# Rotation tables of sine and cosine alone, and a reordered first stretch, in a paged attention kernel

**Trace summary.** How to read it: one execution, slowest core, us unless ns; L and a number is a source line. 1 busy time by engine, 2 the same in 40 slices (tenths; PEclk the granted TensorE clock), 3 DMA queues, 4 the chain that set the end, 5 groups by cost and what they waited for, 6 DMA issues and landing times.

```text
span 2395.8 us, 59098 instructions
## 1 busy us (share of the span) xinstructions
PE 2289.9 (96%) x15361; PEld 2065.5 (86%) x15361; DVE 1822.5 (76%) x5844; ACT 1140.0 (48%) x2725; POOL 1127.6 (47%) x1344
## 2 busy tenths in 40 slices
PE   3599999999999999999999999999999999999996
PEld 2489999999889999999898999999898999999981
DVE  7577877777887787777778777777788777777767
ACT  3254444445554444444554444444555444444445
POOL 6244544454554454445555445444545544544450
PEclk7799999999999999999999999999999999999999
DMA  8887777778887877877888777777787777776753
GB/s 252 276 238 227 222 221 228 216 221 242 239 254 221 235 216 217 229 221 225 250 234 246 226 228 219 216 230 223 232 249 236 220 214 212 208 210 203 223 163 128
DMA packets 723457, 537.31 MB, mean 224 GB/s; under 512 B 78752, under 2 KB 638128, under 8 KB 723248
## 3 DMA queue, kind: packets, MB, share of 16 engines
q1 hardware_dynamic: 538224, 330.11, 46.8%
q0 software_dynamic: 37408, 134.78, 19.0%
q10 hardware_dynamic: 147680, 70.84, 10.5%
HBM read 492.43 MB, written 47.19 MB: 225 GB/s over the span
## 4 chain that ended last, share of the span: by engine, by line
PE 85%; DVE 7%; SPq 2%; ACT 2%; issue 2%; DMA 1%; ACTq 1%; POOL 0%; DVEq 0%; POOLq 0%
PE pF L1247 34%; PE pO L1339 18%; PE pS L1247 15%; PE pPT L1320 9%; PE pO L1340 4%; PE pQ L1292 3%; PE pPN L1321 2%; SPq L355 1%; DVE PB L959 1%; ACT PB L762 1%; ACTq L355 1%; DVE QU L993 0%; DMA TAB<-tabd 0%; DVE PB L1068 0%; DVE PB L974 0%
## 5 line engine op out<-in xcount | busy, mean ns | idle before, releaser
L762 ACT ACTIVATE PB<-PB,BIAS 128x544 f32<-128x544 f32 x512 | 384.4, 751 | 680.4 <-DVE BIAS L959 680.0
L959 DVE CUSTOM_DVE_ANT_0 PB<-pS,MASK 128x544 f32<-128x544 f32 x512 | 369.9, 722 | 340.2 <-PE pS L1247 337.5
L1339 PEld LDWEIGHTS pO<-PTS,VV 128*128 128x128 f32 x4096 | 526.3, 192 | 60.6 <-DVE OTL L942 27.8
L1339 PE MATMUL pO<-PTS,VV 128*128 128x128 f32 x4096 | 543.3, 276 | 21.2 <-DVE OTL L942 20.5
L624 POOL DMA_INDIRECT VV<-in_vc,IDXC x256 | 269.9, 1054 | 565.8 <-PE pO L1340 368.8
L1247 PE MATMUL pS<-KK,QTH 128*128 128x288 f32 (+1 forms) x2048 | 456.1, 312 | 1.4 <-DVE QTL L942 0.9
L645 POOL TENSOR_TENSOR RSTD<-RV,EXPO 128x4 f32<-128x4 f32 (+1 forms) x192 | 185.3, 965 | 488.3 <-DVE RV L997 488.3
L1247 PE MATMUL pF<-WH,XH 128*128 128x512 f32 x768 | 316.2, 412 | 46.1 <-DVE WL L942 29.4
L1320 PE MATMUL pPT<-IDENT,PB 128*128 128x128 f32 x2048 | 333.8, 286 | 2.5 <-DVE PB L974 2.3
L1247 PEld LDWEIGHTS pS<-KK,QTH 128*128 128x128 f32 x2048 | 321.5, 191 | 2.3 <-issue 2.0
L1247 PE MATMUL pF<-WH,XL 128*128 128x512 f32 x768 | 315.5, 411 | 0.0
(11 more groups left out here) (110 smaller groups left out, 3877.3 us busy)
## 6 DMA issues: line engine op xcount, KB each, us to landing
KK<-kd SPq DMA_DIRECT2D x3088, 64.0 KB
KK<-kd ACTq DMA_DIRECT2D x1008, 64.0 KB
ACC<-accd SPq DMA_DIRECT2D x64, 256.0 KB
accd<-ACC SPq DMA_DIRECT2D x64, 256.0 KB
XR<-in_xT SPq DMA_DIRECT2D x63, 256.0 KB
TAB<-tabd SPq DMA_DIRECT2D x63, 256.0 KB
kd<-KOUT SPq DMA_DIRECT2D x26, 512.0 KB, 4.4
STAGE<-in_wqkv SPq DMA_DIRECT2D x13, 512.0 KB
```

What stands on the lines that cost most here:

```text
L762: nc.scalar.activation(PB[:, u % 2, :], PB[:, u % 2, :], ACT.Exp, bias=BIAS[:, u:u + 1], scale=-1.0, accum_out=RSUM[:, u:u + 1]).then_inc( ...
L959: nc.vector.tensor_tensor_reduce(out=PB[:, u % 2, :], in0=pSC, in1=MASK[:, u // 2 % 2, :], scale=-SCALE, scalar=3e38, op0=ALU.add, op1=ALU ...
L1339: mm(pO[:, 0:P], VV[:, b, k, hk * D:(hk + 1) * D], PTS[:, u % 2, k, :], start=(k == 0), stop=False)
```

**Starting point.**

| what | value |
|---|---|
| time, median of 3 runs | 2395.96 us (2394.3 to 2399.76) |
| profiled execution: its own time, its span | 2397.58 us, 2395.8 us |
| PE busy | 2289.9 us (96%) |
| DVE busy | 1822.5 us (76%) |
| ACT busy | 1140.0 us (48%) |
| POOL busy | 1127.6 us (47%) |
| DMA | 537.31 MB, mean 224 GB/s |

**Computes.**

```python
def _rmsnorm(t, w):
    var = jnp.mean(t * t, axis=-1, keepdims=True)
    return t * jax.lax.rsqrt(var + EPS) * w
def _rope(t, pos):
    freqs = pos[..., None] * inv_freq
    cos, sin = jnp.cos(freqs)[:, :, None, :], jnp.sin(freqs)[:, :, None, :]
    t1, t2 = (t[..., :D // 2], t[..., D // 2:])
    return jnp.concatenate([t1 * cos - t2 * sin, t2 * cos + t1 * sin], axis=-1)
# x: 64 sequences x 32 tokens x 512; 32 query heads, 8 key heads, D = 128
q = _rope(_rmsnorm((x @ Wq.T), q_norm_w), pos)
k = _rope(_rmsnorm((x @ Wk.T), k_norm_w), pos)
v = x @ Wv.T
# keys and values: 16 cached pages of 32 tokens by block_table, then the 32 new ones
probs = softmax(where(valid, q @ k_all.T * SCALE, -1e30))
x = x + (probs @ v_all).reshape(64, 32, 4096) @ Wo.T
x = x + per_session_network(x)
```

**Change tried.** Four things are done. The tables hold only cosine and sine (a quarter of the bytes), made by ScalarE's Sin with a bias, and the norm weights are multiplied in where the head is normalised, one VectorE instruction for each head in place of one for each third. The angles of tile 0 are computed first and alone, straight into the table of that tile; those of all tiles follow later. Eight chunks in place of nine are split ahead of the first tile, by VectorE in place of GpSimd, and the store of a later chunk moves from the odd tile to the end of the even one. The first reload of the running sum reads `x` itself, and the copy of `x` goes away. On SyncE's queue the keys of sequences 0 to 2 come in one block ahead of the table stores.

```diff
-AHEAD = CHUNKS + 1
+AHEAD = CHUNKS
-for _ in range(4):
-    _unit = 2.0 ** (math.frexp(_left)[1] - 8)
+for _ in range(2):
+    _unit = 2.0 ** (math.frexp(_left)[1] - 11)
...
 # SyncE
+            for k in range(CHUNKS):
+                sp.wait_ge(v_kl, k + 1)
+                store_k(sp, k, kout(k))
             sp.wait_ge(v_xl, 1)
             load_x(sp, 1)
-            for k in range(AHEAD):
-                sp.wait_ge(g_kl, k + 1)
-                store_k(sp, k, kout(k))
+            sp.wait_ge(v_place, NP)
+            sp.wait_ge(d_kd, CHUNKS * 16)
+            for b in range(BT - 1):
+                load_k(sp, 0, 0, b, 0, NPP)
+            for i in range(2):
+                sp.wait_ge(a_sin, 3 + i)
+                sp.dma_start(tabd[:, :, 1 - i, :].rearrange("t p f -> p t f"),
+                             TRIG[:, i, :].rearrange("p (t f) -> p t f", f=HALF)).then_inc(d_tabs[i], 16)
             sp.wait_ge(v_wl, 5)
             load_wo(0, 0)
-            sp.wait_ge(v_place, NP)
-            sp.wait_ge(d_kd, AHEAD * 16)
-            load_k(sp, 0, 0, 0, 0, NPP)
-            for g in range(4):
-                tabs_out(g)
-                load_k(sp, 0, 0, 1, g * 4, g * 4 + 4)
-            for g in range(4, NT // 2):
-                tabs_out(g)
-                load_k(sp, 0, 0, 2, g * 4 - 16, g * 4 - 12)
-            sp.dma_start(accd[0].rearrange("t p n -> (t p) n"), x).then_inc(d_x0, 16)
...
             def acc_in(p, t):
-                sp.dma_start(ACC[:, :], accd[bass.ds(p, 1), bass.ds(t, 1)]...)
+                src = x.rearrange("(t p) n -> t p n", p=P)[bass.ds(t, 1)] if p == 0 else accd[p - 1, bass.ds(t, 1)]
+                sp.dma_start(ACC[:, :], src.rearrange("b p n -> p (b n)")).then_inc(d_acc, 16)
...
 # SyncE, in each tile
-                if c is not None and par == 1:
-                    sp.wait_ge(v_kl, c - (AHEAD - 1))
-                    store_k(sp, c, KOUT[:, :, :, :, :])
...
+                if c is not None and par == 0:
+                    sp.wait_ge(v_kl, c + 1)
+                    sp.sem_inc(s_step, 1)
+                    store_k(sp, c, KOUT[:, :, :, :, :])
                 if known(t) == 0:
                     load_wo_kin(p, 2)
                 if ahead or nxt:
                     keys(p1, T + 1, t1, 2)
...
 # GpSimd
-            for k in range(AHEAD):
-                pool.wait_ge(a_kh, k + 1)
-                h, low_k = (kout(k)[:, :, :, i, :] for i in range(2))
-                low(low_k, by_page(kin(k)), h).then_inc(g_kl, 1)
-            pool.wait_ge(g_kl, AHEAD)
+            pool.wait_ge(v_kl, CHUNKS)
...
 # ScalarE
+            nc.scalar.activation(TAB[:, 1, :], ANG[:, 0:HALF], ACT.Sin).then_inc(a_sin, 1)
+            nc.scalar.activation(TAB[:, 0, :], TURNS[:, 0:HALF], ACT.Sin, bias=HALF_PI[:, 0:1], scale=-1.0).then_inc(a_sin, 1)
             for j in range(3):
                 projected(0, j, 0, start=True)
             qth(0, 0, 0)
+            act.wait_ge(v_angle, 2)
+            nc.scalar.activation(TRIG[:, 0, :], ANG, ACT.Sin).then_inc(a_sin, 1)
+            nc.scalar.activation(TRIG[:, 1, :], TURNS, ACT.Sin, bias=HALF_PI[:, 0:1], scale=-1.0).then_inc(a_sin, 1)
...
 # VectorE, in each tile: normalise
-                nc.vector.tensor_tensor(q, q, RSTD[:, h0:h0 + n].unsqueeze(2).to_broadcast([P, n, D]), ALU.mult).then_inc(v_qn, 1)
+                for h in range(h0, h0 + n):
+                    q = QN[:, h * D:(h + 1) * D]
+                    last = nc.vector.scalar_tensor_tensor(out=q, in0=q, scalar=RSTD[:, h:h + 1], in1=NW[:, 0 if j else 1, :],
+                                                          op0=ALU.mult, op1=ALU.mult)
+                last.then_inc(v_qn, 1)
...
 # VectorE, ahead of the first tile
+            angles(0, 1)
...
             xl(0)
             for k in range(4):
                 first_wl(k)
-            for part in TURN_PARTS:
-                link(nc.vector.scalar_tensor_tensor(out=ANG, in0=TURNS, scalar=-part, in1=ANG, op0=ALU.mult, op1=ALU.add))
...
+            for k in range(CHUNKS):
+                first_kl(k)
             for k in range(4, PIECES):
                 first_wl(k)
-            tables(TAB[:, :, :].unsqueeze(1), 0, 1)
+            mask(0, 0, 0)
             squares(0, 0)
             squares(0, 1)
             normalise(0, 0)
-            dve.wait_ge(g_kl, CHUNKS)
-            tables(TABS[:, 0], 0, 2)
-            normalise(0, 1)
             squares(0, 2)
-            tables(TABS[:, 1], 2, 2)
+            normalise(0, 1)
+            angles(0, NT)
             qtl(0, 0, 0)
             normalise(0, 2)
             qtl(0, 1, 0)
-            for g in range(2, NT // 2):
-                dve.wait_ge(d_tabs[g - 2], 16)
-                tables(TABS[:, g % 2], g * 2, 2)
...
-            mask(0, 0, 0)
-            qtl(0, 2, 0)
             xl(1)
+            dve.wait_ge(a_sin, 4)
+            link(nc.vector.memset(PN[:, :, :], 0.0))
+            qtl(0, 2, 0)
```

More of the change, by code:

```diff
@@ L48 @@
 PI_DOWN = 3.1415925
-C_ID, C_RAMP, C_FREQ, C_IOTA = 0, P, P + L, P + L + HALF
-C_TOK = P + 2 * L + HALF
+C_ID, C_RAMP, C_IOTA, C_FREQ = 0, P, P + L, P + 2 * L
+C_TOK = C_FREQ + HALF
 C_PAIR = C_TOK + 1
@@ L61, with cond_resid_kernel @@
 SUB = PSIZE // BLK
-def cond_resid_kernel(nc, x, xT, wqkv, wo, norm_w, kT, vc, pages, table, lens, lens_b, sess_c, sess_b, chan, seq,
+def cond_resid_kernel(nc, x, xT, wqkv, wo, norm_w, kT, vc, pages, table, lens, lens_p, sess_c, sess_b, chan, seq,
                       w_sess, b_sess, w2, b2, cst, out):
@@ L101, in cond_resid_kernel @@
         ACC = sb("ACC", [P, HID])
-        TAB = sb("TAB", [P, 4, D])
+        TAB = sb("TAB", [P, 2, HALF])
+        NW = sb("NW", [P, 2, D])
         IDENT = sb("IDENT", [P, P])
@@ L108, in cond_resid_kernel @@
         PAIR = sb("PAIR", [P, NP + 1])
+        HALF_PI = sb("HALF_PI", [P, 1])
         BIAS, RSUM, RS = sb("BIAS", [P, UN]), sb("RSUM", [P, UN]), sb("RS", [P, UN])
@@ L115, in cond_resid_kernel @@
         IDXW = sb("IDXW", [P, NT], U32)
-        ANG = PB[:, :, :].rearrange("p i k -> p (i k)")[:, 0:NT * HALF]
+        ANG = PTS[:, :, :, :].rearrange("p i k n -> p (i k n)")
         TURNS = PN[:, :, :].rearrange("p u k -> p (u k)")
-        SIN = MASK[:, :, :].rearrange("p i k -> p (i k)")[:, 0:NT * HALF]
-        TABS = VV[:, 2:4, :, :].rearrange("p b (t h) c -> p b t (h c)", h=2).rearrange("p b t (c d) -> p b t c d", d=D)
+        TRIG = VV[:, 2:4, :, :].rearrange("p b k c -> p b (k c)")
         KIN0 = VV[:, :, :, :].rearrange("p b (a k) c -> p (b a) (k c)", k=2)
         KOUT0 = KK[:, :, :, :, :, :].rearrange("p b s h l k -> p (b s h l k)")
[L123 to L127, removed]
+        LENP, LENI, LENBI = ACC[:, 0:NT], ACC[:, NT:2 * NT].bitcast(I32), ACC[:, 2 * NT:2 * NT + B].bitcast(I32)
+        SMALL = ACC[:, 128:128 + HALF + NP + 2]
+        FREQ = SMALL[:, 0:HALF]
         VF = VV[:, :, :, :].rearrange("p b k c -> p (b k c)")
@@ L144, in cond_resid_kernel @@
         L1_SESS, L1_PAR = 1 + BT, 1 + 4 * BT
-        D_IDX, D_SMALL, D_CST = 2, BT + 2, 4
+        D_IDX, D_SMALL, D_CST = 2, 2, 3
         def bank(name, shape):
@@ L159, in cond_resid_kernel @@
         pSC = pS[:, S_FROM:S_FROM + KEYS]
-        accd = nc.dram_tensor("accd", (NP + 1, NT, P, HID), F32, kind="Internal").ap()
-        tabd = nc.dram_tensor("tabd", (NT, P, 4 * D), F32, kind="Internal").ap()
+        accd = nc.dram_tensor("accd", (NP, NT, P, HID), F32, kind="Internal").ap()
+        tabd = nc.dram_tensor("tabd", (NT, P, 2, HALF), F32, kind="Internal").ap()
         kd_tensor = nc.dram_tensor("kd", ((NP * CHUNKS + 2) * CHUNK, P, 4 * S), F32, kind="Internal")
@@ L166, in cond_resid_kernel @@
         kd_bytes = kd_tensor.reshape([(NP * CHUNKS + 2) * CHUNK * PAGE_BYTES // 4]).bitcast(U8).ap()
-        d_idx, d_cst, d_small, d_x0, d_tab, d_xr, d_acc, d_out, d_wk = (
-            sem("d_" + n) for n in ("idx", "cst", "small", "x0", "tab", "xr", "acc", "out", "wk"))
+        d_idx, d_cst, d_small, d_tab, d_xr, d_acc, d_out, d_wk = (
+            sem("d_" + n) for n in ("idx", "cst", "small", "tab", "xr", "acc", "out", "wk"))
         d_w = [sem(f"d_w{i}") for i in range(4)]
@@ L173, in cond_resid_kernel @@
         d_v = [sem(f"d_v{i}") for i in range(BT)]
-        d_kin = [sem(f"d_kin{i}") for i in range(AHEAD)]
+        d_kin = [sem(f"d_kin{i}") for i in range(AHEAD + 1)]
         d_kd, d_page = sem("d_kd"), sem("d_page")
-        d_tabs = [sem(f"d_tabs{i}") for i in range(NT // 2)]
+        d_tabs = [sem(f"d_tabs{i}") for i in range(2)]
         t_s, t_pt, t_pv, t_qkv, t_op, t_qt = (sem("t_" + n) for n in ("s", "pt", "pv", "qkv", "op", "qt"))
@@ L181, in cond_resid_kernel @@
             sem("v_" + n) for n in ("kl", "pn", "max", "norm", "otl", "rs", "ss", "var", "qn", "v"))
[L182 to L185, removed]
+        v_qtl, v_xl, v_wl, v_wol, v_op, v_mask, v_idx, v_angle, v_own, v_place = (
+            sem("v_" + n) for n in ("qtl", "xl", "wl", "wol", "op", "mask", "idx", "angle", "own", "place"))
```

(162 more changed lines are left out.)

6 lines of the change are left out of this document (removed).

**Estimate beforehand.** TensorE was taken as the bound in the steady part (busy 1193.18 of 1200 us), the start as waiting on VectorE's and SyncE's serial queues. 2396 - 17 (start) + 2 (normalising) = 2381 us, range 2368 to 2394.

**Outcome.** Change in run time: +0.22%.

The changed kernel took 2402.08 us, median of 19 runs (2398.7 to 2405.6), the kernel before 2396.8 us on the same chip (19 runs). The ratio is 1.0022, 95% interval [1.0015, 1.0029]: about 5 us slower, where 15 us faster was forecast. The profiled execution has a span of 2401.4 us; in it the engines are busy as follows (the page of the kernel after, its first part).

What follows compares the result with a forecast made beforehand.

Steps and rivals of the forecast that it cites:

- That the start had the time to give: First hundred microseconds: TensorE does 3.29 us of work from 60 to 80 us; the start gives 14 to 20 us, taken as 17.
- Single stations: Start: keys load from about 34 to near 59 us, first scores near 58, keys of sequence 3 near 66.
- The price of ten instructions in a tile: VectorE's normalising of ten heads one by one: about 1.1 us more in a tile of 36 us.
- Most is hidden; I allow 2 us in all: Steady part: VectorE, busy 926.96 of 1200 us, hides most of the longer normalising; 2 us lost in all.
- The forecast's own way to the other side: Ahead of masked scores: half of 1.1 us shows in 64 tiles, 35 us more, 2414 us; slower by over 0.2%: chance 0.09.
- The store counted as nothing: SyncE's queue: the store of a chunk now waits on VectorE in SyncE's order; nothing was counted for it.

**Why the prediction was wrong.**

The forecast was 2381 us, 17 us gained at the start and 2 us lost later. Measured were 2402.08 us against 2396.8. The main cause is the normalising of one head at a time on VectorE: with it put back to one instruction for each third (which leaves the norm weights out) the changed kernel took 2390.14 us, on a chip where the kernel before took 2397.94, and put alone into the kernel before it made that one 14.3 us slower. The chunk store ahead of the keys is the second, about 8 us.

**That the start had the time to give: right.** It was read from a window of 20 us in which TensorE did 3.29 us of work at half clock. The same window now holds 10.94 us of work at a granted clock of 0.90, and the first addition of a tile's output to the running sum comes 15.8 us sooner. With the normalising by third and the store behind the keys, the rest of the change in place, the kernel took 2382.28 us, 15.7 below the kernel before on the same chip: the start was forecast at 14 to 20. Single stations were off by a few us: the keys were forecast to load from 34 to 59 us and did so from 36.8 to 62.7, the last keys of tile 0 were expected at 66 us and began at 71.0, the scores were expected at 58 us and came at 54.3.

**The price of ten instructions in a tile: right as busy time, in part by luck.** Forecast were 1.1 us more; the timeline shows four heads in 1.13 us where one instruction took 0.68, and two in 0.61 where one took 0.42, which makes 1.1 us more in a tile: (2 x 1.13 + 0.61) less (2 x 0.68 + 0.42). The 0.285 us for each came from the row of another instruction, the squares, which last that long but start 0.21 us apart; the new ones last 0.344 us and start 0.26 us apart.

**"Most is hidden; I allow 2 us in all": this is the step that failed.** It cost 12.9 us, measured as the difference of two kernels that have the store behind the keys and differ in the normalising alone, and 14.3 us in the kernel before (2.7 of them ahead of the first addition, in its profiled execution). Most was hidden, since 48 tiles of the first three passes have 53 us more work, but the 2 us came from no row. VectorE's share of 77% was taken for slack, and the share is an average over steps with very different work; a step is what lies between one masked score and the next. VectorE's instructions start in the order of the program, and the masked score of the next step stands behind the normalising. In an even tile, the fourth to eighth steps also hold masks, a chunk split, squares and low parts, and ahead of its fifth to eighth masked score VectorE no longer waits. The timeline of VectorE in the kernel after, from the seventh to the eighth masked score of one even tile:

```profile
807.16 0.71 DVE L940 CUSTOM_DVE_ANT_0 PB<-pS,MASK 128x544 f32<-128x544 f32 x1
...
808.99 0.50 DVE L955 TENSOR_SCALAR PB<-PB,RS 128x544 f32<-128x544 f32 x1
809.41 1.13 DVE L985 SCALAR_TENSOR_TENSOR QU<-QU,RSTD,NW 128x128 f32<-128x128 f32 x4
810.58 0.69 DVE L997 TENSOR_TENSOR QU<-QU,TAB 128x512 f32<-128x512 f32 x1
811.40 0.69 DVE L923 TENSOR_TENSOR QTL<-pQ,QTH 128x512 fp32r<-128x512 f32 x1
812.01 0.71 DVE L940 CUSTOM_DVE_ANT_0 PB<-pS,MASK 128x544 f32<-128x544 f32 x1
```

No bracket stands behind the masked score at 812.01: it did not wait for TensorE, it came behind the instruction ahead of it, 4.85 us after the one before. In the kernel before, the same two scores of the same tile are 4.25 us apart:

```profile
816.59 0.71 DVE L959 CUSTOM_DVE_ANT_0 PB<-pS,MASK 128x544 f32<-128x544 f32 x1
...
820.84 0.71 DVE L959 CUSTOM_DVE_ANT_0 PB<-pS,MASK 128x544 f32<-128x544 f32 x1
```

TensorE's chain there takes 4.32 us for the step, so VectorE kept pace without holding it up. In the kernel after the chain of waits of the same tile leaves TensorE for VectorE, and from 807.99 to 811.38 us it runs through ScalarE:

```profile
805.19 0.68 DVE KOUT L923
805.87 0.20 DVE QU L974
...
807.16 0.71 DVE PB L940
807.99 0.77 ACTq L352
...
810.77 0.61 ACT QTH L722
...
812.01 0.71 DVE PB L940
```

So in this one step ScalarE was last, by 0.1 us (VectorE's own work ends at 811.27), and that is the store's doing, as told below. What the normalising does by itself shows in the two kernels with the store behind the keys, one by one against by third, as means of 12 even tiles: the wait of 0.61 us ahead of the sixth masked score is used up, the step behind it takes 5.07 us against 4.85, the one from the seventh to the eighth 4.63 against 4.25, and the last step gives 0.33 us back. In all an even tile takes 35.12 us against 34.85. Odd tiles, which split no chunk, use up the same wait but make it all good by their end (34.87 us in both).

In the kernel before with the ten instructions it is the same: even tiles became 0.26 us longer (35.12 us against 34.86) and odd ones not at all (34.86). In the last pass, which has no chunk to split, the ten instructions cost nothing in either kernel. The forecast's own way to the other side, half of the 1.1 us shown in each of 64 tiles, had the mechanism and three times the size: 12.9 us are on average a quarter of 1.1 us in each of the 48 tiles of the first three passes, and more than half of the loss behind the first addition (6.9 of 11.2 us, in the kernel before with the ten instructions) falls into the three changes of pass, where weights are split too.

**The store counted as nothing: wrong, by 7.9 us.** The text named its wait for VectorE, and the first theory after the result blamed that wait too. It isn't: with the wait left ahead of the keys and the store alone behind them the kernel took 2394.71 us, as much as with both moved (2395.21). The store itself, ahead of the keys, costs the time. Behind it SyncE's load of the next page numbers into registers took 2.3 us in the median in place of 0.5 to 0.9, and at each change of pass that load is on the chain. The chain of the kernel after, in the 31st tile (start, us, engine or queue and line; L346 is a load of weights, L368 the store, L352 the register load, L356 the first key); at its head stands a normalising, for which GpSimd's rotation and weight split had to wait:

```profile
1151.35 1.14 DVE QU L985 x4
...
1152.63 1.73 POOL QU L637
...
1156.10 3.20 POOL WL L647 x2
...
1159.38 0.38 SPq L346
...
1159.87 0.41 SPq L368
...
1160.38 2.81 SPq L352
...
1163.27 0.36 SPq L356
```

From there it goes through the keys and the next weights, which land at 1182.02 us and which ScalarE then splits. In ordinary even tiles ScalarE's own register load is slowed as well. It stands on ScalarE ahead of the turned queries (QTH) that the eighth masked score needs; here in the same tile with the normalising by third, first with the store ahead of the keys, then behind them (count, then duration in ns, minimum, median, maximum):

```profile
L352 ACTq TENSOR_LOAD <-PLACE x1: 1332/1332/1332, 873.0 to 873.0; - x1
```

```profile
L352 ACTq TENSOR_LOAD <-PLACE x1: 729/729/729, 870.7 to 870.7; - x1
```

In the mean of 12 even tiles this load took 1.23 us against 0.72, the turned queries came 0.5 us later, and the step from the seventh to the eighth masked score took 4.75 us against 4.25. That the slow loads account for all of the 7.9 us isn't shown, nor why a store slows them.

Still open: in the profiled execution of the kernel with both put back, 4.9 of its 17.3 us are lost between the first addition and the 50th, nearly all at the changes of pass. That execution took 2385.33 us, the longest of its kernel's four and 3.1 above their median, so a part of the 4.9 may be its own. No run isolates the rest.

The Trainium skill, "Perfetto Trace Analysis", section "Optimizing Scalar/DVE Operations", says that VectorE has an overhead for every instruction, about 60 ns on SBUF, and that larger operations can improve throughput if the engine is saturated. The trace agrees in direction and shows more here, on an engine that is not saturated on average: 10 instructions in place of 3 cost 1.1 us, some 160 ns for each one added.

**What to carry to other kernels.**

An engine's idle share isn't slack. Before work is added to an engine that takes its instructions in order, read the step in which it lands: in the kernel before, the seventh masked score has no wait ahead of it in even tiles and 0.41 us in odd ones, which would have shown where nothing was left. A large transfer put ahead of small, urgent ones on the same queue cost 7.9 us here though its own wait was harmless, and one run that moves the transfer and leaves the wait tells the two apart.

**What the hardware showed that was not expected.**

Four instructions of VectorE with a scale for each partition and a second operand of 128 columns took 1.13 us back to back; they started 0.26 us apart, while the squares of the same 128 columns started 0.21 us apart in the same trace. In the kernel before, the instruction of the same kind with a constant as its scale, on 128 columns, was followed by the next one after 0.20 us. The Trainium skill, "Vector Engine (DVE) Microarchitecture Reference", section 5.2, gives about 1.04 ns for a column and 75 ns for an instruction after overlap, an estimate of 0.21 us for 128 columns: the squares agree, the scaled products don't, by some 50 ns each.

A register load on SyncE's queue that follows a 512 KB store took 2.3 us in the median when the store went out as soon as VectorE had split the chunk, and 0.6 to 0.7 us when 16 key loads had been issued just ahead of the store. The store landed in 3.3 us in the first case and 5.6 in the second (medians of the kernel after and of the one with the store alone moved). The Trainium skill, "DMA: Bandwidth & Descriptors", section "Latency and other measured facts", gives a floor of about 600 ns for such a load; the median over all of them here is 0.55 us, below that floor.
